# Latent attention with the query-key and value-output weights multiplied once on the chip, and the rotary halves stacked on the partitions

## The chip, the cores and the metric

The kernel runs on one core of one Trainium2 chip. The time is device microseconds from start to end of one execution. TensorE (PE) multiplies, VectorE (DVE), ScalarE (ACT) and GpSimd (POOL) work on SBUF, DVE and ACT also on PSUM, and SyncE (SP) issues most loads and stores. Each engine runs its own list of instructions in order and waits on semaphores for the others.

## The reference

One transformer layer in float32 on a batch of 2 x 1024 tokens of width 512: layer norm, then attention and a mixture of experts side by side, added to the input. Attention, cut to what matters here:

```python
qr = rmsnorm(x @ q_a_w.T)                      # [s, 384]
q  = (qr @ q_b_w.T).reshape(s, 16, 128 + 64)   # per head: 128 plain, 64 rotary
c_kv, k_pe = split(x @ kv_a_w.T, 128)          # latent row 128, shared rotary key 64
kv = (rmsnorm(c_kv) @ kv_b_w.T).reshape(s, 16, 128 + 128)   # per head: key, value
scores = (q_nope . k_nope + rope(q_pe) . rope(k_pe)) * SCALE   # per head
attn = softmax(where(allowed, scores, NEG))    # allowed: 128 best of an index score, causal
out  = (attn @ v).reshape(s, 16 * 128) @ o_w.T
```

Sixteen further index heads give the index score by which `allowed` is picked. The experts: 8 of them, two per token, inner width 1792.

## The kernel before

All products run as three matmuls on float32 values split in two parts: a rounded part ("hi", an ACT copy to fp32r) and the remainder ("lo", a subtraction on DVE or POOL). `three` (L469) issues hi x hi, lo x hi, hi x lo into one PSUM bank. The whole kernel is nine stages with a barrier of all five engines between them (L464).

**Projection stages** (one per batch, b = 0 and 1). Four rounds (`it`) of two tiles of 128 tokens. In a round TensorE transposes x of the round (`turn`, L1593, into banks 0 and 1), multiplies by the joined weights `wa` (`project`, L1603), and then transposes the normalised rows of the round before (`turn_normed`, L1615): 4 blocks of queries and latent row, 3 blocks of keys (`nat_k`: the shared rotary key twice, once for the lanes of the even and once for those of the odd head of a pair with zeros elsewhere, and the index key). ACT and DVE split them to qrT, ckvT, kpT and ikT. DVE's `normalise(it + 1)` (L1096) stands between `turn(it)` and `norms(it)` and needs the next x tiles. POOL prepares `nat_k`. SP loads x tiles; in batch 0 it also fills the rows xs_d for the experts with zeros (16 stores of 512 KB and 7 of 256 KB, L545 to L549), and waits for them before the barrier.

**Index stages** (one per batch) compute the index scores; at the start the split qrT, ckvT and kpT are stored to DRAM, because the experts' buffers overwrite them. **Experts**: one stage over 23 blocks of tokens, in which DVE also picks the 128 best.

**Attention stages** (one per batch): 16 heads in pairs, a loop over pairs with both heads (u = 0, 1) written out. For a head, 8 row tiles of 128 queries; row tile i has (i + 1) x 128 keys. `scores` (L1771) multiplies chunks of up to 512 keys: three matmuls qn x kT and three qp x kpT. DVE's `mask_and_max` (L1329) reads the scores and adds the mask, ACT's `exponentials` (L850), DVE's `invert` (L1338), and POOL's `normalise` (L1533) follow (row tile 7: ACT's `normalise_last`, L861). TensorE transposes the probabilities (`turn_probs`, L1785) in column blocks kt, ACT and DVE split each block (`block_hi`, `block_lo`), and `values` (L1797) multiplies it by v. `turn_probs`, the projections and their splits take turns in three shared banks (4 to 6), counted by `first_group`, `bank_use` and `shared_bank`; `sh_full`, `sh_hi` and `sh_read` say filled, rounded, read.

Between the two halves of a head's value products stands `project` (L1742): the projections for the next head in the order of PROJECTIONS (L64). These are 2 halves of the queries (3 x 3 matmuls of 512 columns each), 2 of the keys (3 each), 2 groups of values (4 tiles x 3 of 128 columns each), and, once a pair, 2 halves of the rotary queries (9 each). Row tiles 0 to 3 of the next head's scores are strewn between and behind them (SCORES_AT). A rotary half is turned by DVE with three products and a sum to `py` (L1280), rounded by ACT to qp, its remainder taken by DVE (`rotary_lo`, L1293). The head's weights (`wh`: 384 query, 128 key, 128 value columns) are loaded by SP, rounded by ACT (L667), and their remainder taken by POOL (L1426), as are a pair's rotary weights `wp`.

**Output stages** (one per batch): per head, the attended rows oT come back from DRAM, ACT rounds them (L941) and DVE takes the remainder (L1390); the output weights `ow` are loaded, rounded by ACT (L943) and their remainder taken by POOL (L1575); TensorE adds 8 token tiles x 3 matmuls of 512 columns (`head_rows`, L1842). POOL also gathers the experts' rows, which DVE mixes into the output, and in batch 0 issues the six loads that bring the split qrT, ckvT and kpT of batch 1 back.

## Time and profile before

| | |
|---|---|
| median of 3 timed runs | 3302.34 us (3302.16 to 3302.41) |
| profiled execution, its own time | 3302.13 us |
| its span | 3300.1 us |
| mean granted TensorE clock | 0.969 |
| busy, share of the span | PE 93%, DVE 66%, ACT 51%, POOL 45% |
| stages, us from the span's start | projection 0 to 112.7, index to 305.6, projection to 409, index to 628, experts to 1938, attention 1944.4 to 2514.3, output to 2630.7, attention to 3199.5, output to 3300.1 |

A busy time is the union of an engine's instructions. Matmuls overlap in their pipeline, so one matmul's own duration (0.39 us for 512 columns) is longer than its distance from the next one's start. "Idle before" is the time for which an engine did nothing before an instruction, with the instruction that released it. The granted clock is TensorE's as a share of 2.4 GHz.

### The profile page before, as it was taken

Reading aid. Unit: us, or ns where it says so; the run is one execution under the profiler, and the core shown is the slowest. Engines: PE = TensorE matmul, PEld = TensorE weight load, DVE = VectorE, ACT = ScalarE, POOL = GpSimd, SP = SyncE. Lnnn points to the kernel's source line nnn. Section 1 sums busy time; section 2 is a strip of 40 time slices with the busy share of each in tenths; the row PEclk is TensorE's granted clock in tenths of the full one; section 3 lists DMA queues with packets and bytes.
Section 4 is the critical chain, followed back from the end, with each engine's and each line's share of the span. In section 5 each row is a group of like instructions: output and inputs, shape, how many; then the busy total and the mean of one; then the engine's idle time right before and its main releaser. Section 6 shows DMA issues by size and latency. Waiting matters only on the chain.

```text
span 3300.1 us, 59520 instructions
## 1 busy us (share of the span) xinstructions
PE 3084.5 (93%) x18918; PEld 2741.1 (83%) x18918; DVE 2181.1 (66%) x4128; ACT 1680.4 (51%) x3245; POOL 1494.7 (45%) x1129
## 2 busy tenths in 40 slices
PE   5798579899999999999999989999996999999989
PEld 4586568799999999999999978888885788888877
DVE  5597489788888888888655565556553455555644
ACT  3354345555555555555555545555553255555542
POOL 4454357445544444445555543343343333334334
PEclk8899789899999999999999999999998999999999
DMA  6201122656555556555676620000005400000025
GB/s 219 95 19 35 59 108 95 253 191 207 198 194 207 195 193 209 191 204 201 214 241 235 232 81 27 26 30 23 29 24 194 159 19 31 28 26 30 23 93 178
DMA packets 114504, 413.86 MB, mean 125 GB/s; under 512 B 12544, under 2 KB 19712, under 8 KB 112256
## 3 DMA queue, kind: packets, MB, share of 16 engines
q1 hardware_dynamic: 97616, 365.00, 32.0%
q0 software_dynamic: 6848, 29.36, 2.3%
q10 hardware_dynamic: 9968, 18.62, 1.6%
q8 instruction: 36, 0.59, 0.1%
q14 instruction: 36, 0.29, 0.0%
HBM read 346.34 MB, written 66.58 MB: 125 GB/s over the span
## 4 chain that ended last, share of the span: by engine, by line
PE 44%; issue 24%; POOL 20%; DVE 7%; ACT 3%; DMA 2%; POOLq 1%; SPq 0%; DVEq 0%; ACTq 0%
POOL wdn_lo L1526 19%; PE banks L471 14%; PE banks L473 13%; PE banks L472 13%; PE banks L1793 4%; DVE acc L1193 2%; ACT banks L752 1%; DMA g_b<-ys_d,slots 1%; DVE probs L1334 1%; DMA wi_raw<-in_wi 0%; DVE turned L1180 0%; POOLq L466 0%; DVE scaled L1179 0%; ACT qrT_hi L714 0%; DVE kT_lo L1320 0%
## 5 line engine op out<-in xcount | busy, mean ns | idle before, releaser
L1526 POOL TENSOR_TENSOR wdn_lo<-we,wdn_hi 128x512 fp32r<-128x512 f32 x322 | 675.4, 2098 | 640.9 <-ACT wdn_hi L793 640.0
L471 PE MATMUL banks<-xeT_hi,wgu_hi 128*128 (+2 forms) x2576 | 722.2, 280 | 6.0 <-DVE wgu_lo L1093 4.2
L473 PE MATMUL banks<-xeT_hi,wgu_lo 128*128 (+2 forms) x2576 | 724.4, 281 | 0.0
L472 PE MATMUL banks<-xeT_lo,wgu_hi 128*128 (+2 forms) x2576 | 724.3, 281 | 0.0
L1538 POOL TENSOR_SCALAR probs<-probs,rinv 128x128 f32<-128x128 f32 (+6 forms) x224 | 349.1, 1565 | 715.4 <-DVE rinv L1340 715.4
L471 PEld LDWEIGHTS banks<-xeT_hi,wgu_hi 128*128 128x128 f32 x2576 | 494.8, 192 | 28.1 <-DVE wgu_lo L1093 8.6
L472 PEld LDWEIGHTS banks<-xeT_lo,wgu_hi 128*128 128x128 f32 x2576 | 494.9, 192 | 10.6
L473 PEld LDWEIGHTS banks<-xeT_hi,wgu_lo 128*128 128x128 f32 x2576 | 495.1, 192 | 0.0
L1093 DVE TENSOR_TENSOR wgu_lo<-we,wgu_hi 128x1024 fp32r<-128x1024 f32 x322 | 398.5, 1238 | 5.5 <-ACT wgu_hi L781 5.5
L1334 DVE CUSTOM_DVE_ANT_0 probs<-banks,acc 128x128 f32<-128x128 f32 (+7 forms) x256 | 192.6, 753 | 232.4 <-PE banks L473 231.2
L781 ACT ACTIVATE wgu_hi<-we 128x1024 fp32r<-128x1024 f32 x322 | 339.1, 1053 | 7.2 <-POOLq L466 7.2
L786 ACT ACTIVATE sg<-banks 128x256 f32<-128x256 f32 (+1 forms) x322 | 113.0, 351 | 421.4 <-PE banks L473 421.1
L895 ACT ACTIVATE PT_hi<-banks 128x512 fp32r<-128x512 f32 (+3 forms) x384 | 187.9, 489 | 208.0 <-PE banks L1793 208.0
L1351 DVE TENSOR_TENSOR PT_lo<-banks,PT_hi 128x512 fp32r<-128x512 f32 (+3 forms) x384 | 212.8, 554 | 118.8 <-ACT PT_hi L895 118.0
L1227 DVE TENSOR_TENSOR hT_lo<-hf,hT_hi 128x256 fp32r<-128x256 f32 (+1 forms) x322 | 127.7, 396 | 151.3 <-ACT hT_hi L792 148.3
L853 ACT ACTIVATE probs<-probs,nmax 128x128 f32<-128x128 f32 (+7 forms) x256 | 197.9, 773 | 53.3 <-DVE nmax L1334 53.3
L471 PE MATMUL banks<-wdn_hi,hT_hi 128*128 128x512 f32 x546 | 221.2, 405 | 1.5 <-POOL wdn_lo L1526 1.5
L472 PE MATMUL banks<-wdn_lo,hT_hi 128*128 128x512 f32 x546 | 216.0, 396 | 0.0
L1193 DVE SCALAR_TENSOR_TENSOR acc<-banks,iw,acc 128x256 f32<-128x256 f32 (+6 forms) x224 | 189.5, 880 | 39.4 <-ACT banks L752 35.8
L473 PE MATMUL banks<-wdn_hi,hT_lo 128*128 128x512 f32 x546 | 213.4, 391 | 0.0
L752 ACT ACTIVATE banks<-banks 128x256 f32<-128x256 f32 (+6 forms) x224 | 154.0, 689 | 103.0 <-PE banks L473 100.0
L1793 PE MATMUL banks<-ident,probs 128*128 128x128 f32 x1152 | 192.6, 276 | 9.2 <-ACT probs L865 5.2
(265 smaller groups left out, 7616.4 us busy)
## 6 DMA issues: line engine op xcount, KB each, us to landing
we<-in_we SPq DMA_DIRECT2D x322, 768.0 KB, 4.4
oT_d<-oT SPq DMA_DIRECT2D x64, 256.0 KB, 2.0
oT_raw<-oT_d SPq DMA_DIRECT2D x32, 512.0 KB, 3.3
wh_raw<-in_wh SPq DMA_DIRECT2D x32, 320.0 KB, 2.9
xs_d<-zero SPq DMA_DIRECT2D x16, 512.0 KB, 5.5
xe<-xs_d SPq DMA_DIRECT2D x16, 512.0 KB, 5.8
ys_d<-ye ACTq DMA_DIRECT2D x16, 512.0 KB, 5.6
ow_raw<-in_ow SPq DMA_DIRECT2D x32, 256.0 KB, 3.7
```

What stands on the lines that cost most here:

```text
L471: pe.matmul(out, left[0], right[0], start=start, stop=False, skip_group_check=True)
L472: pe.matmul(out, left[0], right[1], start=False, stop=False, skip_group_check=True)
L473: return pe.matmul(out, left[1], right[0], start=False, stop=stop, skip_group_check=True)
L781: act.activation(wgu[0][:, m % 2, :], we[:, r, 0:2 * D], ACT.Copy).then_inc(wguhi_ok.sem, wguhi_ok.step)
L853: act.activation(a, a, ACT.Exp, bias=nmax[:, i:i + 1], scale=-1.0, accum_out=row_sum[:, i:i + 1]).then_inc(exps.sem, exps.step)
L1093: dve.tensor_tensor(wgu[1][:, q, :], we[:, r, 0:2 * D], plain(wgu[0][:, q, :]), ALU.subtract).then_inc(wgulo_ok.sem, wgulo_ok.step)
L1193: dve.scalar_tensor_tensor(a, scores_psum(r, EXT[i]), iw[:, i, bass.ds(h, 1)], a, ALU.mult, ALU.add).then_inc(acc_ok.sem, acc_ok.step)
L1334: dve.tensor_tensor_reduce(probs[:, OFF[i]:OFF[i + 1]], scores_psum(i % 2, EXT[i]), acc[:, OFF[i]:OFF[i + 1]], -SCALE, 3.0e38, ALU.add, AL ...
L1351: dve.tensor_tensor(PT[1][:, jj % 3, lo:512], banks[:, shared_bank(u, o), lo:512], plain(PT[0][:, jj % 3, lo:512]), ALU.subtract).then_inc ...
L1526: pool.tensor_tensor(wdn[1][:, q, :], we[:, m % NWR, 2 * D:], plain(wdn[0][:, q, :]), ALU.subtract).then_inc(wdnlo_ok.sem, wdnlo_ok.step)
L1538: pool.tensor_scalar(a, a, rinv[:, i:i + 1], None, ALU.mult).then_inc(p_norm.sem, p_norm.step)
L1793: last = pe.transpose(out[:, (i - 4 * s) * P:(i - 4 * s + 1) * P], probs[:, OFF[i] + kt * P:OFF[i] + kt * P + P], ident[:])
```

## The change

The key projection of the latent rows and the value projection are no longer made for tokens. For each head the product of its query weights (384 x 128) and key weights (128 x 128), and the product of its value weights and output weights (128 x 512), are made once on the chip. Queries come out in the space of the latent row; scores are their product with ckvT; the value product runs on the latent rows themselves (`ckvN`, untransposed, kept like ckvT); the output stage uses the multiplied output weights.

- The products (`absorb`) are made in the projection stages, one head per token tile: 9 matmuls of 128 columns to bank 0, 3 of 512 to bank 1. SP loads the raw weights `wx` (1152 columns, 576 KB), ACT rounds them, POOL takes the remainder; ACT and DVE split the product to `ab` (384 + 512 columns), SP stores both parts to DRAM (`ab_d`, 448 KB each). The next x transposes wait until DVE has read the product (banks 0 and 1).
- The attention stages load split query weights (two loads of 192 KB a head) straight into `wq`; nothing of a head's weights is rounded or split there. The output stages load split output weights (two loads of 256 KB a head), after the multiplication of the head two back.
- Rotary part: qp[0] and qp[1] each hold the head's rounded rotary query in its own partitions and its remainder in those of the other head; kpT holds the key in all four groups of partitions. Two matmuls (by kpT hi and kpT lo) take the place of three. ACT writes two copies, DVE takes the remainder in four instructions on 32 partitions each. `nat_k` has two blocks instead of three and is not cleared any more.
- The order in a head: query halves, score tiles 0 and 1 of the next head, then the second half of the row blocks with tiles 2 and 3 behind blocks 1 and 2; a pair's rotary halves are projected one in each head (behind block 4 in the even head, ahead of block 0 in the odd one).
- The zero fill of xs_d moves from projection stage 0 to index stage 0, strewn between the loads of its heads.

The diff, cut to its core:

```diff
-                        elif c < 4:
-                            last = three(pe, out, cut(wh, slice(None), slice(384, 512)), cut(ckvT, slice(None), tok))
-                        else:
-                            for t in range(4):
-                                row = ((c - 4) * 4 + t) * P
-                                last = three(pe, out[:, t * P:t * P + P], cut(ckvT, slice(None), slice(row, row + P)),
-                                             cut(wh, slice(None), slice(512, 640)))
...
-                        three(pe, out, cut(qn, slice(None), rows_i), cut(kT, slice(None), slice(lo, hi)), True, False)
-                        last = three(pe, out, cut(qp, slice(None), rows_i), cut(kpT, slice(None), u, slice(lo, hi)), False, True)
+                        three(pe, out, cut(qn, slice(None), rows_i), cut(ckvT, slice(None), slice(lo, hi)), True, False)
+                        pe.matmul(out, qp[u][:, rows_i], kpT[0][:, lo:hi], start=False, stop=False, skip_group_check=True)
+                        last = pe.matmul(out, qp[u][:, rows_i], kpT[1][:, lo:hi], start=False, stop=True, skip_group_check=True)
...
-                        project(g, (u, NT0), h + 1, 1 - u, hp + u)
+                        for c in range(2):
+                            queries(g, NT0 + c, h + 1, 1 - u, hp + u, c)
+                        pe.wait_ge(sh_read.sem, sh_read.at(g + NT0))
+                        if u == 1:
+                            pe.wait_ge(qplo_ok.sem, qplo_ok.at((b * PAIRS + hp + 1) * 2))
+                        for i in range(2):
+                            scores(h + 1, 1 - u, i)
+                    if u == 1 and not last:
+                        rotary(g, rotary_use(u), hp + 1, 1)
                     for kt in range(NT1):
                         turn_probs(1, kt)
-                        if not tail:
-                            scores_behind(h + 1, 1 - u, len(PROJECTIONS[1 - u]) + kt)
+                        if kt in (1, 2) and not tail:
+                            scores(h + 1, 1 - u, kt + 1)
                         if kt >= 2:
                             values(1, kt - 2)
+                        if kt == ROTARY_AT and u == 0 and not last:
+                            rotary(g, rotary_use(u), hp + 1, 0)
...
+                    for u in range(2):
+                        for half in range(2):
+                            here = slice(half * 64 + u * HALF, half * 64 + u * HALF + HALF)
+                            there = slice(half * 64 + (1 - u) * HALF, half * 64 + (1 - u) * HALF + HALF)
+                            last = dve.tensor_tensor(qp[u][there, tok], py[here, c, :], plain(qp[u][here, tok]), ALU.subtract)
...
+                def absorb(it, a):
+
+                    h = b * NT + it * 2 + a
+                    pe.wait_ge(wx_lo_ok.sem, wx_lo_ok.at(h))
+                    pe.wait_ge(ab_lo_ok.sem, ab_lo_ok.at(h, 1))
+                    keys, values, out = slice(QR, QR + P), slice(QR + P, QR + 2 * P), slice(QR + 2 * P, QR + 2 * P + D)
+                    for k in range(KQ):
+                        three(pe, banks[:, 0, k * P:k * P + P], cut(wx, slice(None), slice(k * P, k * P + P)), cut(wx, slice(None), keys))
+                    three(pe, banks[:, 1, :], cut(wx, slice(None), values), cut(wx, slice(None), out)).then_inc(ab_full.sem, ab_full.step)
 
                 for it in range(NT // 2):
                     turn(it)
                     project(it)
+                    absorb(it, 0)
                     if it:
                         turn_normed(it - 1)
+                    absorb(it, 1)
...
+                    if b or it:
+                        for j in range(2):
+                            n = b * NT + it * 2 + j
+                            sp.wait_ge(normed.sem, normed.at(n, 2))
+                            sp.dma_start(x_sb[:, j, :], x_t[n]).then_inc(x_in[j].sem, x_in[j].step)
+                    raw_weights(b, it)
+                    if it:
+                        absorbed_out(b, it - 1)
```

On ACT a round now runs turn, rounding of wx for its first head, normalise of the next round, norms, rounding of the first product, rounding of wx for the second head, turn_normed, rounding of the second product (in batch 1 with norms and turn_normed by single tiles in between). DVE's remainders stand in the same places. In the attention stage DVE takes the rotary remainder behind block 7 of the even head and behind block 3 of the odd one.

## Rows read from the trace of the kernel before

**Rows 1.** The page: busy us of each engine; POOL's scaling (busy, mean ns).

```profile
PE 3084.5 (93%) x18918; PEld 2741.1 (83%) x18918; DVE 2181.1 (66%) x4128; ACT 1680.4 (51%) x3245; POOL 1494.7 (45%) x1129
...
L1538 POOL TENSOR_SCALAR probs<-probs,rinv 128x128 f32<-128x128 f32 (+6 forms) x224 | 349.1, 1565 | 715.4 <-DVE rinv L1340 715.4
```

**Rows 2.** Windows: from:to, length, busy us per engine, granted clock, DMA share, GB/s.

```profile
1944.40:2514.30 569.90, 560.08 (x3216) 481.95 (x3216) 322.54 (x752) 306.97 (x630) 204.03 (x134) 0.99 0.08 28
2514.30:2630.70 116.40, 90.95 (x386) 74.33 (x385) 45.32 (x40) 27.02 (x35) 51.05 (x40) 0.91 0.62 228
...
0.00:112.70 112.70, 56.62 (x281) 53.14 (x281) 52.33 (x154) 37.71 (x125) 45.95 (x132) 0.83 0.45 160
112.70:305.60 192.90, 177.67 (x816) 144.18 (x816) 164.43 (x217) 100.76 (x158) 96.74 (x79) 0.97 0.14 50
305.60:409.00 103.40, 62.09 (x293) 57.29 (x294) 52.15 (x155) 32.25 (x122) 37.38 (x123) 0.71 0.17 58
...
50.00:60.00 10.00, 3.95 (x23) 3.51 (x21) 5.27 (x20) 5.63 (x21) 6.85 (x26) 0.83 1.04 393
```

**Rows 3.** Timeline of TensorE in attention: start, duration, instruction.

```profile
2224.31 0.39 PE L471 MATMUL banks<-qrT_hi,wp_hi 128*128 128x512 f32 x1
2224.53 0.39 PE L472 MATMUL banks<-qrT_lo,wp_hi 128*128 128x512 f32 x1
...
2233.42 0.28 PE L471 MATMUL banks<-wh_hi,ckvT_hi 128*128 128x128 f32 x1
2233.53 0.27 PE L472 MATMUL banks<-wh_lo,ckvT_hi 128*128 128x128 f32 x1
```

**Rows 4.** Timeline behind a head's last score tile: PE, DVE, ACT.

```profile
2222.59 0.22 PE L471 MATMUL banks<-PT_hi,v_hi 128*128 128x128 f32 x1
...
2222.91 1.23 DVE L1334 CUSTOM_DVE_ANT_0 probs<-banks,acc 128x1024 f32<-128x1024 f32 x1 [2.26 <-PE banks L473]
...
2224.17 1.15 ACT L853 ACTIVATE probs<-probs,nmax 128x1024 f32<-128x1024 f32 x1 [0.50 <-DVE nmax L1334]
```

**Rows 5.** Groups by form: busy us, mean ns, idle before. Attention, index stage.

```profile
L1351 DVE TENSOR_TENSOR PT_lo<-banks,PT_hi 128x512 fp32r<-128x512 f32 x12 | 8.3, 691 | 3.4 <-ACT PT_hi L895 3.4
...
L895 ACT ACTIVATE PT_hi<-banks 128x512 fp32r<-128x512 f32 x12 | 7.2, 598 | 6.0 <-PE banks L1793 6.0
...
L1180 DVE TENSOR_TENSOR turned<-banks,rope_s 32x512 f32<-32x512 f32 x32 | 21.9, 685 | 0.4
```

**Rows 6.** Timeline of TensorE, one round of projection stage 0.

```profile
60.82 0.45 PE L471 MATMUL banks<-wa_hi,xT_hi 128*128 128x384 f32 x1 [2.54 <-DVE xT_lo L1117]
...
70.46 0.60 PE L1623 MATMUL banks<-ident,nat_q 128*128 128x128 f32 x4
...
75.71 1.08 PE L1623 MATMUL banks<-ident,nat_q 128*128 128x128 f32 x4 [4.33 <-DVE ikT_lo L1150]
...
81.40 0.69 PE L471 MATMUL banks<-wa_hi,xT_hi 128*128 128x384 f32 x1 [2.25 <-DVE xT_lo L1117]
```

**Rows 7.** Single lines, each with ns min/median/max; the first is POOL's.

```profile
L1435 POOL TENSOR_TENSOR wa_lo<-wa_raw,wa_hi x1: 6312/6312/6312, 16.5 to 16.5; 128x2912 fp32r<-128x2912 f32 x1
...
L1109 DVE TENSOR_SCALAR xn<-x_sb,ln_mv,ln_r x16: 545/546/4908, 18.2 to 353.3; 128x512 f32<-128x512 f32 x16
...
L1390 DVE TENSOR_TENSOR oTr_lo<-oT_raw,oTr_hi x32: 1211/1226/3089, 2518.6 to 3286.9; 128x1024 fp32r<-128x1024 f32 x32
...
L1296 DVE TENSOR_TENSOR qp_lo<-py,qp_hi x32: 691/691/694, 1953.0 to 3129.2; 128x512 fp32r<-128x512 f32 x32
```

**Rows 8.** TensorE's two waits in output stage 0; loads with KB, us to landing.

```profile
2522.16 0.77 PE L471 MATMUL banks<-ow_hi,oTr_hi 128*128 128x512 f32 x1 [7.75 <-POOL ow_lo L1575]
...
2549.67 0.80 PE L471 MATMUL banks<-ow_hi,oTr_hi 128*128 128x512 f32 x1 [14.69 <-DVE oTr_lo L1390]
...
ow_raw<-in_ow SPq DMA_DIRECT2D x16, 256.0 KB, 3.6
...
x_sb<-in_x SPq DMA_DIRECT2D x8, 256.0 KB, 3.1
```

More of the change, by code:

```diff
@@ L77, in index_slot, with shared_bank, first_use, first_split @@
     return at % 3, 2 if at < 2 else 3
[L80 to L98 removed]
+def shared_bank(tail, o):
+    return 4 + (o - tail) % 3
+def first_use(b, h, tail):
+    return b * PER_BATCH + START + h * PER_HEAD - tail
+def first_split(b, h):
+    return b * (H * SPLITS) + 2 + h * SPLITS
+def rotary_use(u):
+    return NT0 + 2 + (ROTARY_AT + 1) * (u == 0)
+def second_use(u, last, kt):
+    if last and u == 1:
+        return NT0 + kt
+    return NT0 + 2 + kt + (not last and (u == 1 or kt > ROTARY_AT))
+def second_split(u, last, kt):
+    return NT0 + kt + 2 * (not (last and u == 1))
 GROUP = (2, 1)
@@ L221, in build @@
         nat_q = place("nat_q", [P, 4, QR + KVR])
-        nat_k = place("nat_k", [P, 4, 3, P])
+        nat_k = place("nat_k", [P, 4, 2, P])
         ikn = place("ikn", [P, ID])
@@ L233, in build @@
         wa = pair("wa", [P, KD, NA])
+        wx_raw = place("wx_raw", [P, 2, NW])
+        wx = pair("wx", [P, NW])
+        assert cursor[0] <= nc.sbuf_base + SLAB
+        ab = [nc.alloc_sbuf_tensor_at(f"ab_{part}", [P, 2, QR + D], F32R, offset=ACCS + OFF[NT] * 4 + k * 2 * (QR + D) * 4)
+              for k, part in enumerate(("hi", "lo"))]
+        assert KD * NA <= OFF[NT] and 4 * (QR + D) <= OFF[NT]
         cursor[0] = REGION
@@ L268, in build @@
         cursor[0] = REST
-        wh = pair("wh", [P, 640])
         wp = pair("wp", [P, KQ, P])
+        wq1 = pair("wq1", [P, KQ, P])
         HEADS = cursor[0]
         qn = pair("qn", [P, S])
-        qp = pair("qp", [P, S])
-        kT = pair("kT", [P, S])
-        v_ = pair("v", [P, 2, NT, VD])
+        qp = [place(f"qp{u}", [P, S], F32R) for u in range(2)]
         py = place("py", [P, 2, 512])
@@ L289, in build @@
         oT_raw = place("oT_raw", [P, 2, S])
-        ow_raw = place("ow_raw", [P, 2, D])
+        ow = [pair(f"ow{j}", [P, D]) for j in range(2)]
         oTr = pair("oTr", [P, 2, S])
-        ow = pair("ow", [P, 2, D])
         xo = place("xo", [P, NT, D])
@@ L575, in _ @@
                     token_rows(1, 0)
+                else:
+                    sp.wait_ge(zero_ok.sem, zero_ok.at(0))
+                    for k in range(2):
+                        sp.dma_start(xs_pair[k], zero[:]).then_inc(zero_out.sem, zero_out.step)
                 with sp.Fori(1, PAIRS - 1) as hp:
@@ L584, in _ @@
                     token_rows(PAIRS - 1, 1)
+                else:
+                    for k in range(2 * (PAIRS - 1), NPAIR):
+                        sp.dma_start(xs_pair[k], zero[:]).then_inc(zero_out.sem, zero_out.step)
+                    with sp.Fori(0, NSINGLE) as k:
+                        sp.dma_start(xs_one[k], zero[:, 0, :]).then_inc(zero_out.sem, zero_out.step)
                 sp.wait_ge(kept_out.sem, kept_out.at((b + 1) * len(kept) - 1))
@@ L1542, in head_step @@
                     normalise(h, 4)
[L1543 to L1546 removed]
+                    if u == 0 and not last:
+                        pair_weights_lo(b * PAIRS + hp + 1)
                     for i in range(5, NT - 1):
@@ new lines, in turn, with queries @@
+                def turn(use, tail, o):
+                    pe.wait_ge(sh_read.sem, sh_read.at(use + o, 3))
+                    return banks[:, shared_bank(tail, o), :]
+                def queries(use, o, h, u, p, c):
+                    pe.wait_ge(wq_in[u].sem, wq_in[u].at((b * PAIRS + p) * 2 + 1))
+                    out = turn(use, 0, o)
+                    for k in range(KQ):
+                        last = three(pe, out, cut(wq[u], slice(None), k), cut(qrT, slice(None), k, slice(c * 512, c * 512 + 512)), k == 0, k == KQ - 1)
+                    last.then_inc(sh_full.sem, sh_full.step)
@@ L1771, in scores, with rotary @@
+                def rotary(use, o, p, c):
+                    pe.wait_ge(wp_lo_ok.sem, wp_lo_ok.at(b * PAIRS + p))
+                    out = turn(use, 0, o)
+                    for k in range(KQ):
+                        last = three(pe, out, cut(wp, slice(None), k), cut(qrT, slice(None), k, slice(c * 512, c * 512 + 512)), k == 0, k == KQ - 1)
+                    last.then_inc(sh_full.sem, sh_full.step)
                 def scores(h, u, i):
```

422 lines of the change are left out of this document (201 added, 221 removed).

## The prediction

> **What bounds the kernel now.** I first read the page: TensorE is busy 93% of the span [rows 1]. An average over stages with different limits says little, so the windows by stage come next [rows 2]. In the attention stage of batch 0 TensorE is busy 560.1 of 569.9 us at a granted clock of 0.99, while DVE, ACT and POOL have 323, 307 and 204 us: there a removed matmul is removed time as long as nothing else comes late. The two projection stages, where the change puts its new work, are the opposite: TensorE is busy 56.6 of 112.7 us and 62.1 of 103.4, at clocks of 0.83 and 0.71, and every other engine is idle half the time too. They are bound by a chain of handovers, and whatever enters that chain counts in full. The output stage (116.4 us, TensorE 91.0) is bound by TensorE after two waits at its start. Then come the starts of consecutive matmuls, since their busy times overlap [rows 3], the handovers behind a head's last score tile [rows 4, 5], and one round of the projection stage [rows 6].
>
> **What leaves the attention stages.** The distance of two starts is 0.11 us for a 128-column matmul and 0.23 us for a 512-column one [rows 3]; 256 and 384 columns lie between. (a) Key projection: 2 halves x 3 matmuls of 512 = 1.4 us a head. (b) Value projection: 8 x 3 of 128 = 2.7 us. (c) The rotary product needs two matmuls where it had three, in 12 chunks of a head (six of 512 columns, two of each shorter width): 6 x 0.23 + 2 x (0.11 + 0.13 + 0.18) = 2.2 us, of which 1.6 for row tiles 4 to 7. Head 0's projections fall into the start of the stage (below), so a batch loses 15 x 4.03 + 16 x 1.56 + 15 x 0.64 = 95 us, both batches 190. The transposes, value products, query and rotary projections keep their counts. DVE and ACT lose four 512-column roundings a head, ACT and POOL the split of wh; the loads of split query weights (2 x 192 KB a head for 320 KB) lie beside everything (mean 28 GB/s in the stage [rows 2]).
>
> **What is late next in attention.** The projections also covered the softmax of row tile 7. Set t=0 at the first matmul after the last score matmul [rows 4]: DVE masks until 1.5, ACT exponentiates until 2.7, rounds the first query half (queued behind the exponential) until 3.3, DVE takes the rest until 4.0 (0.69 for 512 columns, ACT 0.60 [rows 5]) and inverts; ACT's scaling of tile 7 ends at 5.3, the second query half is split at 6.5, the masks of the next head's tiles 0 and 1 end at 6.8 and 7.2. TensorE: a value product and 18 query matmuls to 4.4, scores 0 and 1 to 5.6, so the transposes that need tile 7 (5.3) are just in time. Behind them: *even head*: score tile 2 waits for mask 0 (0.5 us); the rotary product after block 4 ends at 14.7, DVE's three products and sum run 14.9 to 17.6, block 5's remainder is ready at 18.2 where TensorE could use it at 17.2; with the smaller waits for the bank and for block 7 1.85 us. *Odd head*: rotary 5.6 to 7.7, DVE reads it until 10.0, and block 2, which reuses that bank, waits 0.65 us; at block 3 the new rotary remainder is four instructions on 32 partitions. I price each like the 32-partition product of the index stage, 0.685 us, which is no cheaper than one on 128 [rows 5]; some 0.65 apart they make 2.6 us for the one of 0.69 before. The remainder of block 4 queues behind them and comes at 18.1, TensorE wants it at 16.1: 2.0 us. Sum 2.65. A batch has 8 even and 7 odd handovers: 33 us, both 66. Bounds: 0 if my order of events is off by two microseconds everywhere, and 110 if each wait runs through the next head too. I take 66, which comes from the nearest rows.
> Start of the stage: 36 matmuls instead of 33 before the second query half, then DVE owes two times 2.6 us of rotary remainder ahead of the first score; scores 0 to 3 then run uncovered. Against that 3 value and key groups go and the split of wh (POOL, 640 columns, 1.4 us at the rate of its 2912 [rows 7]) no longer precedes the first matmul. I get the first row block 1 us later per batch: +2 (bounds -8 and +12).
>
> **What enters the projection stages.** Per token tile one head's weights: ACT rounds 1152 columns (1.2 us by the 1.15 us of 1024 columns [rows 4]), POOL takes the rest (2912 columns took 6.31 us [rows 7]: 2.5 to 2.8), TensorE 9 matmuls of 128 and 3 of 512 (1.7 us [rows 3], 3.1 at half clock), ACT 384 + 512 columns (1.05), DVE the same (1.15). One round of two tiles takes 20.6 us [rows 6]: 9.7 of projection, 5.2 from the first transposed tile to the second, 5.7 to the next projection. In the new order the first product goes ahead of the transposes, +1.8, and ACT rounds it and the next weights (2.2) ahead of the tile, mostly while the transposes run, +0.6. The 5.7 becomes 9.4: transposes 1.7 at half clock, second product 3.1, ACT 1.05, DVE 1.15, and only then, since products and x share banks 0 and 1, the x transposes and their rounding, 2.4; before, these ran beside the tile's rounding. So +3.8, and +6.2 a round. Its first round has no tile to hide behind: the second product waits for POOL (weights rounded only after the first product: 1.2 + 2.8) and I count +12 (batch 1: +10). The last round pays 5. With batch 1's order (+4.8 a round): 30 + 25 = 55. On SP, the x loads of a round now stand behind waits for the weights' remainder and the products, and behind 0.9 to 1.8 MB of products in the queue: a load of x takes 3.1 us when alone [rows 8], so with that ahead it comes some 4.5 us into the round, DVE normalises ahead of the tile's copies, +1.2 a round in five of them: +6. Sum +61; bounds +20 (if the second product hides wholly) and +110 (if each enters at half clock with both handovers).
> Moving the zero fill (10.2 MB) off this stage gains nothing: TensorE's waits in a round end on DVE [rows 6], on no load; in the index stage the queues carry 50 GB/s [rows 2]. Were that cover gone, it would be some 26 us at the 390 GB/s of the old place [rows 2]. Keys with two blocks instead of three, the copy of ckv and the dropped clearing of nat_k cancel within 0.1 us a tile.
>
> **Output stages.** Neither ACT nor POOL splits ow any more. The first wait of 7.75 us ended on POOL's ow_lo [rows 8]; now DVE's oTr_lo ends it 2.2 us earlier, in batch 1 1.2. The second (14.7) hangs on oT and the gathers behind 8 MB of loads and stays. Later, ow (two loads of 256 KB) may start only when the head two back is multiplied; 3.6 us for one such load [rows 8] and perhaps 1 for the second is below the 5.45 us of a head. -3, bounds -8 and +15.
>
> **Sum.** On the profiled execution's own 3302.1 us (span 3300.1, 2.0 around it; the median of the three timed runs is 3302.3): -190 +66 +2 +61 -3 = -64, so 3238 us.
>
> **Where the skill speaks against it.** POOL's 6.31 us split held up a DVE scaling to 4.91 us whose 15 others took 0.55, and one oTr_lo of 32 took 3.09 instead of 1.23; yet of 32 qp_lo remainders not one exceeded 0.694 [rows 7]. The Trainium skill ("SBUF — State Buffer", Who interferes with whom) says the port pair that DVE and GpSimd share is locked for a whole instruction, and that a DVE instruction with two SBUF inputs contends with a GpSimd one that reads SBUF. The four rotary remainders are of that sort and in odd heads meet POOL's scaling of tiles 2 and 3. By this rule the time would be rival 2's; by the 32 undisturbed rows it would stay at the forecast.
>
> **Rivals.**
> 1. *TensorE stays fed.* Handovers overlap better than I drew, as now, where it is 98% busy [rows 2]. Then 66 and 2 go: 3170. Against: the work between tile 7's scores and its transposes falls by a third. 20%.
> 2. *Remainders held up.* A rotary remainder in odd heads and wx's split each wait for, or hold up, the other engine: a POOL scaling takes 1.6 us on average [rows 1], and 14 odd handovers and 8 rounds make 22 of them, +35: 3273. 18%.
> 3. *Slower: x behind the weight traffic.* In each projection round DVE stands before x, whose load is queued on SP behind waits and up to 3 MB. At 200 GB/s that is 15 us, nothing beside it, and TensorE at half clock adds 3: 18 x 8 = 144 on top, 3382. It decides from 8 us a round. For: x is issued late. Against: the queues ran at 393 GB/s in that very stage [rows 2]. 5%.
> 4. *The rounds hide the products*: +20 instead of +61: 3197. 12%.
> The forecast holds with 45%.
>
> **Chances and range.** A difference of 0.2% (6.6 us) is about what a measurement of this kernel can tell from none. Only rival 3 is slower; a mixture of dearer terms ends near zero with 2%: faster 0.92, same 0.02, slower 0.06. Range 3180 to 3280: it takes in rivals 2 and 4 and the nearer half of rival 1.
>
> **What would show it.** Attention stages of about 508 us each (from 570 and 569) with TensorE near 93% busy; its new waits on DVE's PT_lo and p_turned; no kT or v matmuls, 32-partition remainders near 0.69. Projection stages near 146 and 132 us. Wrong if attention's TensorE share stays at 98% (rival 1), if remainders of 2 us appear (2), or if DVE waits for x_sb (3).

## The result, and the profile after

The changed kernel takes 3273.4 us (median of 4 runs, 3266.6 to 3278.1) against 3302.3 us: ratio 0.9911, interval 0.9892 to 0.993. It is 29 us faster, where 64 were forecast. Its profiled execution took 3266.6 us (span 3264.8), so the stages below account for 35.3 us of span. First the page of the kernel after, to set beside [rows 1]: TensorE's busy time fell by 119 us, the span by 35.

```profile
PE 2965.5 (91%) x17750; PEld 2612.9 (80%) x17750; DVE 2163.3 (66%) x4144; ACT 1617.1 (50%) x3149; POOL 1435.7 (44%) x1083
```

The windows of the stages (columns as in [rows 2]) show where the time went:

```profile
0.00:140.40 140.40, 78.83 (x368) 71.30 (x368) 64.42 (x178) 55.81 (x157) 66.01 (x139) 0.75 0.42 142
140.40:332.20 191.80, 177.88 (x816) 144.21 (x816) 164.47 (x217) 100.72 (x158) 95.81 (x78) 0.96 0.28 103
332.20:460.30 128.10, 83.64 (x382) 75.01 (x383) 66.41 (x179) 50.33 (x154) 57.73 (x130) 0.66 0.43 141
...
1993.20:2522.30 529.10, 481.59 (x2544) 402.98 (x2544) 309.73 (x736) 266.02 (x567) 184.14 (x119) 0.96 0.10 33
2522.30:2639.50 117.20, 91.21 (x384) 74.54 (x384) 36.12 (x40) 17.97 (x18) 20.57 (x25) 0.90 0.74 258
2639.50:3163.00 523.50, 475.71 (x2539) 397.91 (x2540) 309.19 (x736) 265.10 (x566) 184.15 (x119) 0.97 0.10 34
```

| stages (both batches) | measured | by the prediction |
|---|---|---|
| projection | 112.7 and 103.4 to 140.4 and 128.1: +52.4 | +61 |
| attention | 569.9 and 568.8 to 529.1 and 523.5: -86.1 | -190 + 66 + 2 = -122 |
| output | 116.4 and 100.6 to 117.2 and 101.8: +2.0 | -3 |
| the rest | -3.6 | 0 |

The stages of the kernel before are in [rows 2] and in the table of the time and profile before. The projection stages cost 9 us less than forecast, the attention stages gave 36 us less. TensorE's busy time in attention stage 0 fell by 78.5 us and its idle time rose from 9.8 to 47.5. Who it waited for there (us in total, times, longest):

```profile
PE banks L475 <- DVE PT_lo L1389: 25.1, 19, 2.3
PE banks L475 <- issue: 7.1, 1, 7.1
...
PE banks L1841 <- DVE p_turned L1345: 6.2, 14, 0.5
...
PE banks L1841 <- POOL probs L1594: 3.8, 4, 1.2
PE banks L1841 <- ACT probs L916: 2.1, 1, 2.1
```

Since the heads are alike, the start of the mask of each head's last row tile (1024 columns, on DVE) marks the time once in every head. Two such rows of the kernel before (the one between stands in [rows 4]):

```profile
2189.98 1.23 DVE L1334 CUSTOM_DVE_ANT_0 probs<-banks,acc 128x1024 f32<-128x1024 f32 x1 [2.26 <-PE banks L473]
...
2259.62 1.22 DVE L1334 CUSTOM_DVE_ANT_0 probs<-banks,acc 128x1024 f32<-128x1024 f32 x1 [2.22 <-PE banks L473]
```

and three of the kernel after:

```profile
2190.16 1.23 DVE L1372 CUSTOM_DVE_ANT_0 probs<-banks,acc 128x1024 f32<-128x1024 f32 x1 [1.77 <-PE banks L1823]
...
2222.55 1.22 DVE L1372 CUSTOM_DVE_ANT_0 probs<-banks,acc 128x1024 f32<-128x1024 f32 x1 [1.79 <-PE banks L1823]
...
2253.13 1.23 DVE L1372 CUSTOM_DVE_ANT_0 probs<-banks,acc 128x1024 f32<-128x1024 f32 x1 [1.80 <-PE banks L1823]
```

I call the distance across the second half of an even head the even gap, across that of an odd head the odd gap. Each batch has 7 of both and one last gap, in which no rotary product is left. "Forecast" is the old gap less the prediction's 6.23 us of matmuls, the moved rotary product (2.07) added to the even and taken from the odd gap, and the predicted waits (1.85 and 2.65). "At full clock" is the gap of the heads in which TensorE keeps its full clock throughout: 12 of the 14 even ones and 5 of the 14 odd ones.

| gap, us | before | forecast | after, at full clock | after, mean of 14 |
|---|---|---|---|---|
| even | 32.93 | 30.62 | 30.52 | 30.75 |
| odd | 36.76 | 31.11 | 32.35 | 33.00 (32.3 to 33.8) |
| last (one a batch) | 32.85 | 28.5 | 26.5, 26.9 | |

The even gap is right to 0.1 us; the odd gap is the miss. DVE in the second half of an odd head of the kernel after (start, duration, instruction):

```profile
2197.89 0.69 DVE L1343 TENSOR_TENSOR p_scaled<-banks,rope_c 128x512 f32<-128x512 f32 x1 [1.00 <-PE banks L477]
2198.59 0.69 DVE L1344 TENSOR_TENSOR p_turned<-banks,rope_s 64x512 f32<-64x512 f32 x1
2199.30 0.68 DVE L1345 TENSOR_TENSOR p_turned<-banks,rope_s 64x512 f32<-64x512 f32 x1
2200.02 0.69 DVE L1348 TENSOR_TENSOR py<-p_scaled,p_turned 128x512 f32<-128x512 f32 x1
...
2203.76 0.69 DVE L1389 TENSOR_TENSOR PT_lo<-banks,PT_hi 128x512 fp32r<-128x512 f32 x1
...
2204.55 3.07 DVE L1358 TENSOR_TENSOR qp<-py,qp 32x512 fp32r<-32x512 f32 x4
2207.65 0.69 DVE L1389 TENSOR_TENSOR PT_lo<-banks,PT_hi 128x512 fp32r<-128x512 f32 x1
```

The four remainders of 32 partitions take 3.07 us in every odd head, where 2.6 were forecast and the even heads have 2.77: the second of the four takes 0.98 us instead of 0.68 there, beside a scaling of 128 x 384 on POOL. The remainder of block 4 stands behind them. TensorE's rows there, the last of them at block 2 of the next head's first half:

```profile
2205.70 0.38 PE L1841 MATMUL banks<-ident,probs 128*128 128x128 f32 x2
2208.40 0.50 PE L475 MATMUL banks<-PT_hi,ckvN_hi 128*128 128x512 f32 x1 [2.31 <-DVE PT_lo L1389]
...
2219.48 0.39 PE L475 MATMUL banks<-PT_hi,ckvN_hi 128*128 128x256 f32 x1 [0.62 <-DVE PT_lo L1389]
```

All 14 odd heads have this wait of 2.31 us. Behind 9 of them TensorE's matmuls take nearly twice as long for some 3 us (384 columns start 0.32 us apart and not 0.17, so at the level of 1.2 GHz). The first rows are of the odd head ahead of this one, the last is the window (columns as in [rows 2]) of such a stretch in a later one, with a granted clock of 0.50:

```profile
2144.84 0.49 PE L475 MATMUL banks<-PT_hi,ckvN_hi 128*128 128x512 f32 x1 [2.31 <-DVE PT_lo L1389]
...
2146.08 0.52 PE L476 MATMUL banks<-PT_lo,ckvN_hi 128*128 128x384 f32 x1
2146.40 0.52 PE L477 MATMUL banks<-PT_hi,ckvN_lo 128*128 128x384 f32 x1
...
2148.43 0.63 PE L476 MATMUL banks<-ckvT_lo,qn_hi 128*128 128x512 f32 x1
...
2337.50:2340.00 2.50, 2.50 (x10) 2.20 (x9) 0.48 (x2) 0.28 (x1) 1.13 (x1) 0.50 0.00 0
```

At the start of attention stage 0 DVE takes eight remainders in a row, 5.58 us together, and TensorE's first score product of the stage comes after a wait of 7.07 us:

```profile
2005.80 5.58 DVE L1358 TENSOR_TENSOR qp<-py,qp 32x512 fp32r<-32x512 f32 x8
...
2011.48 0.44 PE L475 MATMUL banks<-ckvT_hi,qn_hi 128*128 128x128 f32 x1 [7.07 <-issue]
```

In the projection stage, the end of one round of the kernel after (against [rows 6]): the second product's matmuls end, ACT and DVE round it (1.05 and 1.2 us), only then come the transposes of x, which share its banks.

```profile
69.34 1.09 PE L1673 MATMUL banks<-ident,nat_q 128*128 128x128 f32 x4 [4.96 <-DVE ikT_lo L1196]
...
70.50 0.46 PE L475 MATMUL banks<-wx_hi 128*128 128x128 f32 x1
...
74.09 0.49 ACT L765 ACTIVATE ab_hi<-banks 128x384 fp32r<-128x384 f32 x1 [1.53 <-PE banks L477]
...
75.66 0.74 DVE L1202 SCALAR_TENSOR_TENSOR ab_lo<-banks,kv_ln,ab_hi 128x512 fp32r<-128x512 f32 x1
76.55 1.94 PE L1650 MATMUL banks<-ident,xn 128*128 128x128 f32 x8 [2.50 <-DVE ab_lo L1202]
79.05 0.69 PE L475 MATMUL banks<-wa_hi,xT_hi 128*128 128x384 f32 x1 [0.56 <-DVE xT_lo L1163]
```

### The profile page after: what moved, and what is told of

Read it like the earlier page. It is cut to its first block, busy times and chain, and to the rows that moved or that the text cites. A ratio compares the mean times of both kernels' runs of the same rounds, so it can differ in the third digit from the quotient of the medians.

```text
span 3264.8 us, 56964 instructions
## 1 busy us (share of the span) xinstructions
PE 2965.5 (91%) x17750; PEld 2612.9 (80%) x17750; DVE 2163.3 (66%) x4144; ACT 1617.1 (50%) x3149; POOL 1435.7 (44%) x1083
## 4 chain that ended last, share of the span: by engine, by line
PE 29%; issue 27%; POOL 20%; DVE 7%; ACT 3%; DMA 2%; POOLq 1%; DVEq 0%; SPq 0%; ACTq 0%
POOL wdn_lo L1583 19%; PE banks L475 8%; PE banks L477 7%; PE banks L476 7%; PE banks L1841 2%; PE banks L1823 2%; PE banks L1822 2%; DVE PT_lo L1389 1%; DVE probs L1372 1%; DVE acc L1251 1%; DMA g_b<-ys_d,slots 1%; DVE p_turned L1345 1%; DVE p_turned L1344 1%; ACT qn_hi L921 1%; ACT PT_hi L939 0%
## 5 line engine op out<-in xcount | busy, mean ns | idle before, releaser
L939 ACT ACTIVATE PT_hi<-banks 128x512 fp32r<-128x512 f32 (+3 forms) x384 | 180.0, 481 | 179.9 <-PE banks L1841 179.9
L1841 PE MATMUL banks<-ident,probs 128*128 128x128 f32 x1152 | 192.7, 281 | 24.8 <-DVE p_turned L1345 12.4
L475 PE MATMUL banks<-PT_hi,ckvN_hi 128*128 128x512 f32 (+3 forms) x384 | 160.8, 419 | 54.0 <-DVE PT_lo L1389 50.1
```

Source lines behind the costliest of these rows:

```text
L475: pe.matmul(out, left[0], right[0], start=start, stop=False, skip_group_check=True)
L1841: last = pe.transpose(out[:, (i - 4 * s) * P:(i - 4 * s + 1) * P], probs[:, OFF[i] + kt * P:OFF[i] + kt * P + P], ident[:])
```

## The experiments

All are the changed kernel with one edit, unless told otherwise. The kernel before was timed beside each group: 3301.6 to 3303.2 us.

**The changed kernel again.**

> The changed kernel once more, on the chip of the next three, as their yardstick: 3273 us again. Its four earlier times lie 11.5 us apart (3266.6 to 3278.1) where those of the kernel before lie 0.5 apart. If stretches at TensorE's lower clock behind the new waits make the difference (theory A), the spread is here again and the times lie between 3262 and 3282; if it came from that chip or that hour (rival), they agree within 2 us.

3267.8 us (3263.9 to 3269.3), ratio 0.9892 (0.9876 to 0.9907). This is the number that the next ones are compared with. The spread of 5.4 us is smaller than the first 11.5, and here the kernel before had 4.9 itself, so the spread decides nothing. Again 9 of its 14 odd gaps are over 32.5 us.

**Three of the four remainders left out.**

```diff
-                    for u in range(2):
-                        for half in range(2):
+                    for u in range(1):
+                        for half in range(1):
```

> Left out: three of the four 32-partition remainders of the rotary queries (the low halves of those rows stay unrounded), everywhere. Takes 2.3 us of DVE's work from each half pair. Theory A (DVE's four remainders, 3.07 us together, hold up the remainder of block 4 for which TensorE waits 2.3 us in each odd head): these waits go, 14 x 2.3 = 32 us, 4.6 us at each start of an attention stage, and most of the lower-clock stretches, about 12 to 20 us: 3215 to 3225 us. Rival B (the lower clock has nothing to do with these waits): only the waits go, 3232. Rival C (block 4 waits for ACT's or TensorE's part of the chain, and DVE is only late with it): 3260 or more.

This kernel leaves work out, so it no longer computes the layer and serves the timing alone. 3214.7 us (ratio 0.9733, 0.9719 to 0.9746), 53 us less: theory A, 0.3 us beyond the edge of its range; rivals B and C fall. The 14 odd gaps are 29.9 us in the mean and not 33.0 (43.6 us in all), and the first last-row mask comes 33.7 and 34.3 us after the stage's first matmul and not 40.0 and 38.9. Of the even gaps 10 stay at 30.5 and 4 are 32.1, against 2 before: not every stretch at the lower clock hangs on the wait of 2.31 us.

**Matmuls in the place of the wait.**

```diff
                     for kt in range(NT1):
                         turn_probs(1, kt)
+                        if kt == 6 and u == 1 and not last:
+                            for _ in range(9):
+                                pe.matmul(banks[:, 1, :], ckvT[0][:, 0:P], ckvT[0][:, 0:512], start=True, stop=True)
```

> Added: nine matmuls of 512 columns in each odd head (2.07 us, into a PSUM bank that nobody reads), at the place where TensorE waits 2.3 us for block 4. They take the place of the wait and shorten no other engine's work. Theory A (each wait of 2 us risks a stretch of 3 us at half clock behind it): the odd heads keep their length at best, 32.3 us, the ones of 33 to 34 us disappear, 8 to 15 us in all: 3258 to 3265. Rival B (the clock falls by itself): the time stays at 3273 within 3 us. Rival D (the matmuls come when TensorE has other work): up to 29 us longer, 3300.

3257.6 us (0.9869, 0.9854 to 0.9884): with 126 matmuls more, 10 us less, 0.4 beyond the edge of theory A's range. The two intervals overlap, so the gaps must decide: the 14 odd gaps sum to 451.7 us and not 462.0, none is over 32.5, and no stretch at the lower clock follows any of those places. Two even gaps are 32.1 us, as in the changed kernel. Theory A holds for the odd heads: behind a wait of 2.3 us the lower clock often comes, and it costs some 10 us over both stages on top of the waits.

**Rotary products ahead of the queries, remainders dealt out.**

```diff
-    return NT0 + 2 + (ROTARY_AT + 1) * (u == 0)
+    return NT0
...
+PARTS = ((), (), (), (), (), (0,), (1,), (2, 3)), ((), (), (), (0,), (1,), (2,), (3,), ())
...
-                            if u == 1 and kt == 3:
-                                rotary_lo(hp + 1, 1)
...
+                            for part in PARTS[u][kt]:
+                                rotary_lo(hp + 1, u, (part,))
...
+                    if not last:
+                        rotary(g, rotary_use(u), hp + 1, u)
                     if not tail:
                         for c in range(2):
-                            queries(g, NT0 + c, h + 1, 1 - u, hp + u, c)
+                            queries(g, NT0 + (not last) + c, h + 1, 1 - u, hp + u, c)
```

> The rotary product of either half moves ahead of the head's two query products (in the odd head it stood before block 0, in the even head behind block 4), and DVE's four remainders are dealt out one by one over the last blocks. Nothing is left out. Theory A: DVE then does its 2.8 us of rotary work while TensorE multiplies queries, where DVE has room (it is idle 5 of 12 us there), the waits on p_turned (0.5 us) and on blocks 4 and 2 (3.1) of an odd head and most of the 1.6 us of an even one go, and with them the lower-clock stretches: 14 x 3.3 + 14 x 1.1 + 12 = 73 us off at most, I expect 45 to 70: 3203 to 3228. Rival E (DVE is simply full in these stages, and a wait that goes here comes back at another block): less than 15 us off, over 3258.

3227.4 us (0.9767, 0.9754 to 0.9781), 40 us less, at the dear end of the range. The even gap is 29.7 and the odd usually 30.9; 4 of the odd ones are 32.0 to 32.1, with a stretch at the lower clock though no wait ahead of it is over 0.6 us. Its waits in attention stage 0 show what is left: no wait over 0.6 us on a remainder, but 41 of them, so rival E is right in part: waits that went here came back, smaller, at other blocks.

```profile
PE banks L476 <- DVE PT_lo L1393: 15.8, 41, 0.6
```

**One remainder of 128 partitions, moved by DMA.** On top of the kernel with the rotary products ahead:

```diff
+                    dve.tensor_tensor(p_rest[:], py[:, c, :], plain(qp[0][:, c * 512:c * 512 + 512]), ALU.subtract).then_inc(qplo_ok.sem, qplo_ok.step)
...
+                    for u in range(2):
+                        for half in range(2):
+                            here = slice(half * 64 + u * HALF, half * 64 + u * HALF + HALF)
+                            there = slice(half * 64 + (1 - u) * HALF, half * 64 + (1 - u) * HALF + HALF)
+                            sp.dma_start(plain(qp[u][there, c * 512:c * 512 + 512]), plain(p_rest[here, :])).then_inc(qp_in[c].sem, qp_in[c].step)
```

> As rotary_early, and DVE forms the remainder of a rotary half in one instruction on 128 partitions (0.69 us for 3.07) into a tile of its own; four DMAs of 64 KB move its rows to the partitions of the other half. Theory A, sharpened: in rotary_early TensorE still waits 15.8 us a batch in 41 short waits (0.4 us) since DVE's remainders, dealt out one by one, each push a block's. 2.4 us less per half ends them: 31 halves x some 0.9 us = 28, to 3195 to 3208. Rival H (a DMA between partitions comes too late or disturbs the stores): the first scores of the next head wait 2 us or more: 3227 or later.

3197.9 us (0.9684, 0.9671 to 0.9698), 30 us less again. The gaps are 28.8 and 29.5 throughout and no odd gap shows the lower clock. Its rows for the instruction (ns min/median/max) and the DMAs (KB, median us to landing):

```profile
L1371 DVE TENSOR_TENSOR p_rest<-py,qp x32: 670/679/693, 2002.6 to 3037.4; 128x512 fp32r<-128x512 f32 x32
...
qp<-p_rest SPq DMA_DIRECT2D x128, 64.0 KB, 2.0
```

The even gap checks the saving too: no wait is left in it, and 28.77 us is the old 32.93 less 6.23 plus 2.07. Rival H shows in two ways, in the 8 waits on that DMA in attention stage 0:

```profile
PE banks L478 <- DMA qp<-p_rest: 16.9, 8, 11.1
```

Seven of them are of 0.8 to 0.9 us, one in each odd head. The eighth stands at the start of the stage, 11.1 us where the changed kernel waits 7.07: the four DMAs of a half are issued one after the other, so that the last landed 3.9 us behind the end of the remainder, and DVE waited for them before it began the second half. The first last-row mask comes 43.8 and 42.6 us after the stage's first matmul there, against 40.1 and 39.0 in the kernel that this one stands on, so some 7 us of the DMAs' gain were given away at the two starts.

**Two of the four remainders on POOL.** On top of the kernel with the rotary products ahead:

```diff
+                        done = pool.tensor_tensor(qp[1][there, tok], py[here, c, :], plain(qp[1][here, tok]), ALU.subtract)
```

> As rotary_early, with two of the four remainders of a half on POOL. Theory A: DVE is relieved of 1.5 us per half and TensorE's short waits halve: 3205 to 3218. Rival 2 of the prediction (DVE and POOL hold each other up when both read SBUF): the remainders on DVE beside POOL's take up to the length of POOL's (above 1.2 us instead of 0.77), and the time is 3227 or more.

3213.6 us (0.9731, 0.9718 to 0.9744), 14 us less than with all four on DVE, in theory A's range. But the mechanism of rival 2 is there. The remainders of this kernel, POOL's and DVE's (ns min/median/max), and then those of the changed kernel:

```profile
L1603 POOL TENSOR_TENSOR qp<-py,qp x64: 1261/1282/1777, 2004.7 to 3052.2; 32x512 fp32r<-32x512 f32 x64
L1363 DVE TENSOR_TENSOR qp<-py,qp x64: 681/1117/1755, 2008.5 to 3055.3; 32x512 fp32r<-32x512 f32 x64
```

```profile
L1358 DVE TENSOR_TENSOR qp<-py,qp x128: 678/684/980, 2005.8 to 3106.3; 32x512 fp32r<-32x512 f32 x128
```

With POOL's subtractions in the kernel DVE's took a median of 1.12 us for 0.68, up to 1.76 where they ran beside one. In the changed kernel 42 of the 128 overlap one of POOL's scalings: 14 of them took 0.98, one in each odd head, and the others no more than 0.69. What the Trainium skill ("SBUF — State Buffer", Who interferes with whom) says of a DVE instruction with two SBUF inputs beside a GpSimd one that reads SBUF agrees with the first pair of rows; the last row shows how little of it came about in the change itself, 0.30 us in each odd head.

**The projection stages reordered.**

```diff
                     turn(it)
-                    project(it)
-                    absorb(it, 0)
-                    if it:
-                        turn_normed(it - 1)
-                    absorb(it, 1)
+                    for a in range(2):
+                        project(it, a)
+                        absorb(it, a)
+                    if it:
+                        turn_normed(it - 1)
```

ACT's, DVE's and POOL's orders follow.

> The changed kernel with another order in the projection stages alone: each product of weights stands directly behind the projection of one tile (before the handover of the round before), POOL splits both heads' weights ahead of its work on the keys, and in the first round the weights are rounded before x. Nothing is left out. Theory F (the 24 us that a stage gained are the chain at the round's end: second product, ACT's and DVE's rounding of it, and only then the transposes of x, which share its banks; and in the first round POOL's split): the rounds of 27.5 us become 24 to 25, the first 24.8 becomes 18 to 20, 12 us a stage: 3242 to 3252. Rival G (the stage is longer by the work itself, TensorE's and ACT's and DVE's together): less than 6 us in all, over 3261.

3249.1 us (0.9846, 0.9833 to 0.986), 19 us less than the changed kernel: theory F. In batch 0 the third round takes 23.9 us for 27.6 (TensorE's rows of this kernel, start to start) and the first 18.5 for 24.8; in the second, POOL's split still came late by 3.3 us, so that it took 27.0. More than half of the 19 us is the first rounds', where the edit also rounds the weights ahead of x; what the move of the second product alone gives was not run apart.

```profile
73.14 0.69 PE L475 MATMUL banks<-wa_hi,xT_hi 128*128 128x384 f32 x1 [2.41 <-DVE xT_lo L1157]
...
97.03 0.69 PE L475 MATMUL banks<-wa_hi,xT_hi 128*128 128x384 f32 x1 [2.41 <-DVE xT_lo L1157]
```

**All together.** The remainder by DMA, the rounds reordered, and the first scores of a stage behind the first half only (the edit of the last experiment below).

> remainders_by_dma with the order of rounds_reordered, and at the start of an attention stage the first four score tiles wait for the first half of the rotary queries only. The parts touch different stages, so the savings should add: 3200 - 24 - 5 = 3171, between 3160 and 3185, less than both kernels. If it comes out over 3190, one part takes back what another gives.

3167.4 us (3165.4 to 3175.0), ratio 0.9594 (0.9581 to 0.9607): 134 us faster than the kernel before and near the expected 3171. The remainder by DMA (70 us) and the rounds (19) alone would give 3179; the other 12 are mostly the start's. Against the kernel with the DMAs alone the first last-row masks come 4.4 and 6.1 us earlier in their stages (39.4 and 36.5 us after the first matmul for 43.8 and 42.6).

**A third rotary matmul again.** The low key half is counted twice in the scores, for the timing.

```diff
                         pe.matmul(out, qp[u][:, rows_i], kpT[0][:, lo:hi], start=False, stop=False, skip_group_check=True)
+                        pe.matmul(out, qp[u][:, rows_i], kpT[1][:, lo:hi], start=False, stop=False, skip_group_check=True)
```

> The changed kernel with a third rotary matmul in each chunk of the scores again (the product with the low key half is counted twice), so 12 more matmuls a head, 2.2 us by their starts, 70 us in all. Theory A (TensorE sets the pace, with waits of fixed places): the 1.56 us of row tiles 4 to 7 count in full, and of the 0.64 us of tiles 0 to 3 those of tiles 2 and 3 (0.41) fall before the wait for block 4 and shorten it in odd heads: 70 - 14 x 0.4 - 8 for fewer lower-clock stretches = 56 to 64 longer than the changed kernel's 3268: 3322 to 3334. Rival I (DVE's chain sets the pace in these stages, and a removed matmul was only half worth its time): under 3305.

3325.0 us (1.0071, 1.0057 to 1.0084): 57 us longer than 3267.8, theory A; rival I falls. The even gaps grow by 2.0 us, the odd ones by 1.7 in the mean. So a matmul that leaves these stages is worth its distance between starts but for what sat in the shadow of a wait.

**The zero fill back in the projection stage.**

```diff
                 if b == 0:
+                    with sp.Fori(0, NPAIR) as k:
+                        sp.dma_start(xs_pair[k], zero[:]).then_inc(zero_out.sem, zero_out.step)
+                    with sp.Fori(0, NSINGLE) as k:
+                        sp.dma_start(xs_one[k], zero[:, 0, :]).then_inc(zero_out.sem, zero_out.step)
```

> The changed kernel with the zero fill of the routed rows (10.2 MB) back behind the loads of batch 0's projection stage. Prediction's step: the move gains nothing, so its way back costs nothing: 3268 within 3. Rival J (with 9 MB of weights and products now in that stage the fill would delay x, the weights or the stores): 5 to 26 us longer.

3268.2 us (0.9901, 0.9886 to 0.9916) against 3267.8: nothing, as predicted.

**The first half first.**

```diff
-                pe.wait_ge(sh_read.sem, sh_read.at(first_use(b, 0, 0) - 1))
-                pe.wait_ge(qplo_ok.sem, qplo_ok.at(b * PAIRS * 2 + 1))
+                pe.wait_ge(sh_read.sem, sh_read.at(first_use(b, 0, 0) - 3))
+                pe.wait_ge(qplo_ok.sem, qplo_ok.at(b * PAIRS * 2))
                 for i in range(4):
                     scores(0, 0, i)
```

> The changed kernel with another start of the attention stages alone: the first four score tiles wait for the first half of the rotary queries, whose remainder DVE forms ahead of the second half's product; the second half's comes behind the first four masks. Nothing is left out. In the changed kernel TensorE waits 7.07 us there, in both batches. Theory A (that wait is DVE's two times 3.07 us of remainders): the first row block comes 2 to 4 us earlier a batch: 3268 - 6 = 3262, between 3259 and 3265. Rival K (the wait only moves to row tile 4, which needs the second half): 3268 within 2.

3270.6 us (0.9914, 0.9901 to 0.9928): not theory A's time, and 0.6 us beyond rival K's. The five times lie 11 us apart (3266.5 to 3277.6), so the trace must decide, and it is for rival K in the main: the 7.07 us are gone, and 5.7 us for the remainders come instead (all eight take 5.58 us in the changed kernel, not two times 3.07), with 2.2 at another place, as the waits of this kernel (1990 to 2060 us) show. The first last-row mask of batch 0 comes 1.9 us earlier in its stage than in the changed kernel, a gain that the time does not show.

```profile
PE banks L475 <- DVE qp L1358: 5.7, 1, 5.7
...
PE banks L475 <- DVE nmax L1372: 2.2, 1, 2.2
```

## Why the prediction was wrong

The direction and the place of every large wait were right, the time (3273 for 3238) was not, and one mechanism, the lower clock in attention, was missing. In the profiled execution the attention stages came out 36 us dearer than forecast, the projection stages 9 cheaper, the output stages 5 dearer and the rest 4 cheaper.

- **The failed step: "Odd head: ... Sum 2.65."** The wait on the bank was 0.53 us (0.65 forecast), that for block 4 2.31 (2.0, with the four remainders at 2.6 us for 3.07). But I put two things at nothing: that block 2 of the next head's first half comes up to 0.62 us late, and the clock. TensorE at half clock is priced in the projection stages and nowhere in attention. At full clock an odd gap is 3.9 us over the 28.46 that it would be without waits, and not 2.65; the three waits are 3.5 of that, and the rest I put down to the slower starts behind each wait (0.34 and not 0.23 us to the next one), which no run shows apart. The lower clock adds a mean of 0.65. Together 14 x 1.9 = 26.5 us. The runs with three remainders left out (odd gaps back to 29.9) and with the wait filled (none over 32.5) show the wait and the clock.
- **Start and end of an attention stage.** The forecast had +1 us at the start of each and 1.56 us off for head 0's row tiles 4 to 7, which stand ahead of the first last-row mask: 0.6 us earlier. That mask came 3.5 and 2.9 us later in its stage, and the rest of the stage behind the last one grew by 1.3 us twice: 10 us more than forecast. The wait of 7.07 us is DVE's remainders (left out, the masks come 6.4 and 4.6 us earlier). Another order at the start gained nothing in the changed kernel, and some 10 us in the one with the DMAs.
- **The last gap** gave 3.6 us back: the forecast counted it as an even head of 1.85, but no rotary product stands in it. With the even gaps, 2 us over forecast together because of the two of 32.1, these terms leave 1 us of the 36 open.
- **The even head**, 1.85 forecast: 1.75 measured by the gap at full clock (two waits, 0.37 and 0.86 us). The sum was right, its parts were not: the wait for mask 0 (0.5) did not come.
- **"190 us leave"**: right, as the even gap of the kernel with the DMAs shows to 0.01 us. Put back into a kernel with waits, the third matmul cost 57 us where the starts give 70 and 56 to 64 were expected.
- **The projection stages**, +61 forecast, +52.4 measured. The middle rounds of batch 0 grew by 7.2 and 7.0 (6.2 forecast, 7.4 with x), those of batch 1 by 5.0 and 4.4 (4.8, with x 6.0), the first by 11.4 and 12.6 (12 and 10), the last by 2.5 and 2.7 (5). x was late for DVE, by 1.4 to 3.4 us a round; in the round that begins at 51.3 us ACT then waited 1.2 us for DVE, but TensorE's next transposes waited for the product's rounding and not for x. How much of the +6 is in the 7.2 is not shown. The chain is the one foretold (the rows above), and the reordered rounds took 19 us out of the stages, more than half of it in the first rounds.
- **The output stages**, -3 forecast, +2 measured. The first waits fell as forecast ([rows 8]: 7.75; now 5.50), but the second grew from 14.69 to 17.56 us in batch 0, and in batch 1 a new one on the load of ow_lo took 2.55:

```profile
2558.24 0.79 PE L475 MATMUL banks<-ow_hi,oTr_hi 128*128 128x512 f32 x1 [17.56 <-DVE oTr_lo L1451]
...
3184.86 0.50 PE L475 MATMUL banks<-ow_hi,oTr_hi 128*128 128x512 f32 x1 [2.55 <-DMA ow_lo<-ab_d]
```

- **The rivals.** Rival 2 named almost the time that was measured (3273), but its cause acted only in small: one remainder in each odd head took 0.98 us for 0.68, 14 x 0.30 = 4 us and not 35, and no remainder took 2 us. In the projection stages two small DVE instructions beside POOL's split of wx took 1.97 us for 0.55 and 2.65 for 0.17, in the first rounds alone. So the nearness of its time was chance. Rival 1 falls by the waits and rival 4 by the rounds. For rival 3 DVE did wait for x, its sign, but by 3.4 us at most and not by 8 a round.

Where the gain went can be estimated from two runs: the stacked rotary halves took 57 us of matmuls out (third matmul), and three of the four remainders that they need cost 53 us (left out). In this order of work that half of the change came out nearly even, so what the kernel gained would be the multiplied weights' own. No kernel with the multiplied weights and the old rotary part was run, so this stays an estimate.

Open: why 5 of the 14 waits of 2.31 us are not followed by the lower clock, and why other such stretches (at 2306 and 2436 us, and four each with the remainders left out and with the rotary products ahead) come with no wait over 0.9 us ahead. So the wait of 2.31 us makes the lower clock likely and is not its only cause. Another length of that wait was not tried.

## What to carry to other kernels

Saving matmuls in a stage where TensorE is 98% busy can hand part of the gain to the handovers between the other engines, here more than half of it (86 us gained in the attention stages for 190 taken out); look for the place where two bursts of small instructions stand ahead of a remainder that TensorE wants next, and move the burst to where that engine is idle. A DVE instruction on 32 partitions costs what one on 128 costs (0.684 and 0.679 us here), so rows that must change partitions were better formed in one instruction and moved by DMA. Four such DMAs needed 4 us from the end of the instruction to the last landing, so the rows must be wanted later than that, which at the start of a stage they were not. Price a new wait of two microseconds by more than its length, since TensorE may come back from it at half clock.

## What was not expected of the hardware

- Behind 9 of 14 waits of 2.31 us, in heads otherwise at 2.4 GHz, TensorE ran about 3 us at 1.2 GHz, 0.6 to 1.5 us lost each time; with matmuls in place of the wait, behind none.
- A subtraction on DVE of 32 x 512 took a median of 1.12 us in the kernel in which POOL subtracts too, up to 1.76 beside POOL's, and 0.68 without them. Beside a scaling on POOL of 1.66 us, one of three that overlapped it took 0.98 in each of 14 odd heads.
- DMAs of 64 KB from partitions to partitions landed 2.0 us after their issue (median of 128), beside the stage's stores and loads; four of them, issued one after the other, took 3.9 us from the end of the instruction that made their rows.
